# Filler products of TensorE taken out of the pass of keys and values, but for those ahead of the first mixing

## The edit

In `matrices` the one filler product of 256 columns ahead of the matrices of pairs 1 to 7 is no longer issued; the 24 of pair 0 stay. In `mix` the two of 256 columns ahead of the even tiles 2 to 14 are no longer issued; the 6 of tile 0 stay. Nothing else differs, and no result of a removed product was read.

```diff
@@ matrices(p)
                 wait(pe, s_bd, p - 1)
-                fill(PS[:, MATS[p % 2], 2 * P:4 * P], 24 if p == 0 else 1)
+                if p == 0:
+                    fill(PS[:, MATS[0], 2 * P:4 * P], 24)
                 pe.wait_ge(s_w1i, p + 1)
@@ mix(n)
                 o = PS[:, MIX[n % 3], 0:2 * P]
-                if n % 2 == 0:
-                    fill(o, 6 if n == 0 else 2)
+                if n == 0:
+                    fill(o, 6)
                 if n == 0:
                     pe.wait_ge(s_cj, 1)
```

## What the kernel has to compute

```python
# layers 0 and 1: w = weights[subjects]
x = x + einsum('bct,bcd->bdt', x, w0[subj]) + bias[subj][:, :, None]
x = x + einsum('bct,bcd->bdt', x, w1[subj])
# layer 2: q, k normed and rotated, k and v stored at their positions in the pool,
# the pool gathered by the block table, then a window of 128 keys
q, k, v = x @ Wq.T, x @ Wk.T, x @ Wv.T
k_blocks = k_blocks.at[blk, :, off, :].set(k); v_blocks = v_blocks.at[blk, :, off, :].set(v)
x = x + softmax(mask(q @ k_all.T * SCALE)) @ v_all @ Wo.T
# layer 3: each linear is x @ W + (x @ A[subj]) @ B[subj]
x = x + down(silu(gate(x)) * up(x))
```

## Where the time went without the edit

| | |
|---|---|
| median of 3 runs | 420.39 us (420.16 to 424.45) |
| profiled execution, own time | 424.34 us |
| profiled execution, span | 422.2 us |
| mean granted TensorE clock | 0.976 of full |
| PE busy | 395.0 us (94%) |
| VectorE busy | 249.2 us (59%) |
| ScalarE busy | 196.8 us (47%) |
| GpSimd busy | 169.2 us (40%) |
| filler products in all, L1234 | 106, 26.0 us busy |

### Profiler output for the unedited kernel

One profiled execution on the slowest core, in us unless ns is written; L12 is line 12 of the kernel. 1 busy time (PEld: TensorE's weight loads), 2 busy tenths in 40 slices (PEclk: granted clock), 3 DMA queues, 4 the chain that ended last, 5 costly groups with the idle time before them and its releaser, 6 DMA issues.

```text
span 422.2 us, 9121 instructions
## 1 busy us (share of the span) xinstructions
PE 395.0 (94%) x3610; PEld 312.3 (74%) x3610; DVE 249.2 (59%) x545; ACT 196.8 (47%) x580; POOL 169.2 (40%) x165
## 2 busy tenths in 40 slices
PE   5799989678888999999999999999999999999996
PEld 4577768447557877787888788778878787778884
DVE  5448659687875755675764456468455535443334
ACT  1345355836745644646653545456454646321212
POOL 5777301778556756755754255555000000000000
PEclk9779799989999999999999999999999999999999
DMA  5728468322222032222222121223000000100001
GB/s 149 238 82 284 163 195 273 75 78 66 62 55 78 22 84 70 52 58 78 80 86 62 32 69 34 64 56 90 9 18 2 0 2 2 51 1 0 2 0 50
DMA packets 21623, 30.28 MB, mean 72 GB/s; under 512 B 8085, under 2 KB 16861, under 8 KB 21581
## 3 DMA queue, kind: packets, MB, share of 16 engines
q1 hardware_dynamic: 13664, 15.91, 12.3%
q0 software_dynamic: 7456, 12.97, 11.0%
q10 hardware_dynamic: 460, 0.83, 0.7%
HBM read 31.29 MB, written 4.85 MB: 86 GB/s over the span
## 4 chain that ended last, share of the span: by engine, by line
PE 77%; DVE 9%; issue 5%; DMA 4%; ACT 2%; POOL 2%; DVEq 0%; POOLq 0%; ACTq 0%
PE PS L1434 16%; PE PS L1435 15%; PE PS L1436 15%; PE PS L1226 8%; PE PS L1282 4%; PE PS L1373 4%; PE PS L1427 3%; DVE PEXP L1008 3%; PE PS L1269 3%; PE PS L1418 2%; PE PS L1234 2%; PE PS L1420 2%; DMA k_new<-KVN 2%; DMA WSEL<-in_layers,SIDX 1%; PE PS L1267 1%
## 5 line engine op out<-in xcount | busy, mean ns | idle before, releaser
L426 POOL DMA_INDIRECT KV<-k_new,NIDX x64 | 69.9, 1092 | 77.1 <-DMA KV<-in_kvpool,OIDX 31.8
L418 POOL DMA_INDIRECT KV<-in_kvpool,OIDX x64 | 65.5, 1024 | 34.6 <-issue 18.3
L1434 PE MATMUL PS<-XH,WH 128*128 128x512 f32 x144 | 59.2, 411 | 1.9 <-DVE GA L1046 0.7
L1046 DVE SCALAR_TENSOR_TENSOR GA<-TH,PS 128x512 f32<-128x512 f32 x32 | 22.0, 687 | 64.1 <-ACT TH L590 64.1
L1435 PE MATMUL PS<-XR,WH 128*128 128x512 f32 x144 | 56.3, 391 | 0.0
L1436 PE MATMUL PS<-XH,WR 128*128 128x512 f32 x144 | 56.2, 391 | 0.0
L554 ACT ACTIVATE PEXP<-PS,NMX 128x160 f32<-128x160 f32 x128 | 48.5, 400 | 16.1 <-DVE NMX L997 16.1
L590 ACT ACTIVATE TH<-PS 128x512 f32<-128x512 f32 x32 | 19.1, 598 | 60.7 <-PE PS L1436 60.7
L596 ACT ACTIVATE HH<-HF 128x512 fp32r<-128x512 f32 x31 | 19.6, 632 | 54.3 <-DVE HF L1053 54.3
L1434 PE MATMUL PS<-HH,WH 128*128 128x512 f32 (+1 forms) x97 | 39.1, 404 | 0.0
L1435 PE MATMUL PS<-HR,WH 128*128 128x512 f32 (+1 forms) x97 | 37.8, 390 | 0.0
(11 more groups left out here) (205 smaller groups left out, 808.4 us busy)
## 6 DMA issues: line engine op xcount, KB each, us to landing
WRAW<-in_wmlp SPq DMA_DIRECT2D x6, 576.0 KB, 5.3
MASK<-keys_seen SPq DMA_DIRECT2D x64, 40.0 KB
X<-in_x SPq DMA_DIRECT2D x4, 512.0 KB, 5.6
k_new<-KVN SPq DMA_DIRECT2D x8, 256.0 KB, 3.1
out<-QT SPq DMA_DIRECT2D x8, 256.0 KB, 2.4
KV<-k_new,NIDX POOLq DMA_INDIRECT x80, 2.7
KV<-in_kvpool,OIDX POOLq DMA_INDIRECT x64, 3.0
WRAW<-in_wmlp SPq DMA_DIRECT2D x1, 832.0 KB, 5.7
```

The costliest lines, as they stand in the source:

```text
L418: g.indirect_dma_start(KV0[k % SQ][:, j, :], None, kvpool, bass.IndirectOffsetOnAxis(OIDX[:, QB * k + j:QB * k + j + 1], 0)).then_inc(s_ol ...
L426: g.indirect_dma_start(KV0[k % SQ][:, j, :], None, knew, bass.IndirectOffsetOnAxis(NIDX[:, QB * k + j:QB * k + j + 1], 0), bounds_check=NT ...
L1046: v.scalar_tensor_tensor(GA[:], TH[:], 1.0, PS[:, 0, :], ALU.add, ALU.mult).then_inc(s_ga, 1)
L1434: mm(o, wh, high, start=start, stop=False)
```

## A guess before measuring

The prediction took TensorE to bound the kernel between about 16 and 60 us. Fillers worth 3.4 us, less 0.4 us for shared DMA queues, left 3.0 us off 420.4, so 417.4 us, range 414.0 to 421.5.

## On the chip

The edit saved 0.67% of the run time.

The changed kernel takes 419.4 us in the median of 13 runs (418.69 to 421.47); the kernel before takes 423.32 us in the median of 13 runs taken with it (419.47 to 424.79). The ratio is 0.9933 with a 95% interval of 0.9904 to 0.9962, which is 2.8 us gained (1.6 to 4.0). The medians lie 3.9 us apart and the means 2.9, because the 13 runs of the kernel before fall into two groups, five at 419.5 to 420.4 us and eight at 423.0 to 424.8. The traced execution took 419.49 us against 424.34 us before.

What follows compares the result with a forecast made beforehand.

Steps and rivals of the forecast that it cites:

- its sum for the fillers: In the pass of keys and values, the removed fillers were to give back 3.4 us of TensorE time in all.
- the level that it started from: The whole kernel before the change was taken to run 420.4 us.
- That TensorE bounds the pass: Between about 16 and 60 us TensorE was said to be busy without a gap while VectorE and ScalarE wait.
- that the gain rides along to the end: All 3.4 us should reach the last store of new keys; the gathers behind it and the queries only move earlier.
- The price of a filler: At full clock, two fillers ahead of a mixing hold TensorE 0.31 us, one ahead of the matrices 0.20 us.
- four pairs and four singles at full clock: Ahead of mixings and matrices in the pass, four of each kind at full clock were to give 2.0 us.
- the 0.54 us for the two behind the owner rows: After the small products of the owner rows, a pair of fillers at half clock was said to cost 0.54 us.
- The three fillers ahead of 27 us: Early in the pass, three fillers at half clock were priced at 0.27 us each, 0.8 us together.
- The 0.4 us taken off for the DMA queues: At the last store of new keys, sharing queues with the weights might stretch its 6.50 us; 0.4 us deducted.
- The prediction's rival: Two more 7 us half-clock stretches would cost about 3.5 us each, ending at 424 us; unlikely, slower by over 1%: 0.10.
- forecast gain of 3.0 us: For the whole kernel, 3.0 us of 420.4 were to be gained, after the deduction for the store.

## Looking back

### Why the prediction was right in direction and wrong in its terms

**Main cause.** The gain comes from TensorE's own time ahead of the last store of new keys, where TensorE is busy without a gap. Sixteen of the 21 fillers lay behind the first keys and values, on the chain, and gave about 2.0 us: the stretch that is at full clock in both kernels shrank from 13.61 to 12.64 us for nine of them. In the traced executions 1.35 us more came from the clock: it stayed at half for 3.4 us instead of 6.8 us behind the owner rows (the small products that find the owners of the pool's rows). Measured in all: ratio 0.9933, 2.8 us (1.6 to 4.0), to 419.4 us. The step of the prediction that failed is its sum for the fillers, 3.4 us, where they gave about 2.0; beside it the clock, which it had as a risk of loss, and the level that it started from were wrong.

**That TensorE bounds the pass, and that the gain rides along to the end: right.** From the first to the last products of keys and values the pass takes 33.11 us for 36.41. Behind it the last store, the gathers and the attention only move: from the first products of the MLP on the chain to the end it is 295.2 us after (122.11 to 417.3) and 295.3 us before (126.89 to 422.2). Their rows, in the kernel before and in the changed one:

```profile
126.89 0.47 PE PS L1434
```

```profile
122.11 0.47 PE PS L1435
```

**The price of a filler: mis-sized, and the step that failed.** The prediction read 0.31 us for two and 0.20 us for one from the start of the filler to the start of the next product. Behind the eight products of keys and values a filler starts 1.83 us after their start (28.78 to 30.61), and an fp32 product without fillers 1.92 us after it (28.75 to 30.67), so that distance held 0.09 us that the next product spends in any case. The right reading is from one group of eight products to the next, with and without: three pairs took 12.64 us for 13.61, nine fillers for 0.97 us, 0.108 us each. With three times the fillers the same three pairs took 15.58 us, 18 more for 1.97 us, 0.109 us each. The chain of the kernel before already said so, with 0.22 us for two and 0.11 for one at full clock and 0.43 for two at half:

```profile
25.86 0.43 PE PS L1234 x2
...
28.36 0.11 PE PS L1234
...
30.77 0.22 PE PS L1234 x2
```

The Trainium skill, TensorE: Matmul & The Clock Gate, section "Wait — 56ns, not 53.3ns?", says that back-to-back products start N ÷ 2.4 GHz and about 2.5 ns apart at full clock, an estimate of 0.109 us for 256 columns. The trace agrees with its 0.108 and 0.109 us.

So what the prediction took for 2.0 us, four pairs and four singles at full clock, was 1.3 us (12 x 0.108), and the 0.54 us for the two behind the owner rows were about 0.43, as for the two at 25.86 us (the four late fillers taken out alone gave 0.63 us, two of them at full clock; beside the shorter stretch at half clock they gave 0.46).

**The three fillers ahead of 27 us, put at 0.8 us: partly hidden.** The one ahead of the small mixing-matrix products gave nothing, since the product of the key rows behind it now waits for VectorE:

```profile
22.11 0.36 PE L1226 MATMUL PS<-C,KEY 64*128 64x64 f32 x1 [0.47 <-DVE KEY L808]
22.40 3.78 PE L1283 MATMUL PS<-WQKV,XT 128*128 128x256 f32 x8
```

In this row of the changed kernel TensorE idles 0.47 us for VectorE's KEY and begins keys and values at 22.4 us, not earlier than before (22.1). From there to the second pair only 0.35 us came back in this trace, for two fillers at half clock and one at full. This stretch varies most: 6.54 to 6.88 us in the three other traces of the kernel before, 5.84 in the second of the changed one. Together the fillers' own time was 0.35 + 0.97 + 0.63 = 1.95 us where the prediction had 3.4.

**The 0.4 us taken off for the DMA queues: did not come.** The last store landed 5.88 us after its start, not later than the 6.50 before, and the first product with the second tile's rows came another 0.5 us earlier than the pass alone would give (27.9 us behind the last keys and values, for 28.4). Other traces of the kernel before have 27.9 to 28.2 us there, so these 0.5 us may be the spread.

**The clock, feared as a loss: in the traces it was a gain.** The prediction's rival was that without fillers TensorE would be granted 1.2 GHz for longer. The traces show the opposite. Four traces of the kernel before and the one with only the late fillers out show 6.8 us at half clock behind the owner rows; two of the changed kernel and the one with only the early fillers out show 3.4 us. That is worth 1.35 to 1.5 us: from the fifth to the seventh pair 13.98 us before, 13.35 us with the late fillers out and the long stretch, 12.00 us with the short one, and 12.46 us with the short one and the late fillers still in. Over all timed runs no such gain shows in the mean clock: 0.978 in 13 runs of the changed kernel, 0.980 in 25 of the kernel before. What goes with the length is where the small products of the owner rows end. The last of them, in the kernel before and in the changed one, and then all traces:

```profile
47.08 0.23 PE L1308 MATMUL PS<-FB,E 64*64 64x32 bf16 x1
```

```profile
46.08 0.20 PE L1309 MATMUL PS<-FB,E 64*64 64x32 bf16 x1
```

| kernel | last owner product starts | clock falls | at half clock |
|---|---|---|---|
| before, four traces | 46.97 to 47.79 | at 46.6 to 48.1, within 0.4 us | 6.8 us |
| only late fillers out | 47.24 | 46.8 | 6.8 us |
| changed, two traces | 46.08 and 45.67 | 47.4 and 46.3 | 3.4 us |
| only early fillers out | 45.94 | 46.9 | 3.4 us |
| three times the fillers | 49.01 | 50.3 | 3.4 us |

Where their last one starts 0.6 us or more ahead of the fall, and dense products have begun again, the stretch is short; where it starts within 0.4 us of it, before or after, the stretch is long. The change brings them forward by 1 us, since the fillers ahead of them are gone, and not the fall: that comes 30.7 us after the clock's first fall both in the kernel before (16.4 and 47.1 us) and in the changed one (16.7 and 47.4 us). The kernel with three times the fillers has the short stretch too, so it is not the missing fillers as such. That the owner products cause the fall is shown: with dense products between them the clock stays at 1.00 from 44 to 56 us in both kernels. That their end sets the length fits nine traces, but it is an argument: it was not tested by moving them alone.

**What stays open.** 11 of 25 runs of the kernel before took 418.8 to 420.5 us at a clock of 0.982 to 0.984, and 11 of 13 of the changed kernel 418.7 to 419.9 us at 0.977 to 0.983. Between these the difference is about 1 us, less than the 2.0 us of the fillers. Their mean clock fits that: 0.984 of a span of 418 us is, as an estimate, 13 us at half clock, where the first trace of the kernel before has 20.5 us and 0.980 in the changed kernel is 17 us. So those runs of the kernel before probably paid less for half clock, at places that no trace caught. Whether they too have the short stretch behind the owner rows is not known, and so it stays open how much of the 2.8 us, beyond the fillers' own time, the change gives through the clock. The traced executions differ by 4.9 us: 3.3 in the pass, 0.5 until the second tile's rows, 1.3 for a stretch near 88 us that only some executions have (39.9 us from the first product with the second tile's rows to the MLP's first products with it, 38.6 us in an execution of the kernel before without), less 0.3 by which the changed kernel's first keys and values began later. That the forecast gain of 3.0 us lies near the 2.8 measured is luck: in the traces a sum too large by 1.4 us and a clock gain of 1.35 us that it did not have cancel. It was also set on a level of 420.4 us from three runs; with more runs the kernel before lay at 423.3 us and the changed one at 419.4, 2.0 us above the 417.4 forecast.

### What to carry to other kernels

Price a filler from repeated group to repeated group, with fillers counted, and not from its own start to the next start: a filler starts sooner behind an fp32 group than the next fp32 product would, and here that made 0.22 us look like 0.31. Where the engine is busy without a gap, fillers cost their full time, and they are worth it only if a trace shows that they move a fall or a rise of the clock to the kernel's gain. A drop of the mean granted clock says little until the stretch is placed: 3.4 us at half clock cost 1.3 us near 88 us, behind TensorE's wait for gathered rows, and nothing near 77 us, ahead of it, where the wait took them up. And take more than three runs of a kernel whose times fall into groups: here the median moved by 2.9 us with the number of runs.

### What the runs showed of the hardware

The clock fell although TensorE's records show it busy without a gap: 22 bf16 products of 32 columns over 2.9 us (43.3 to 46.2 us in the changed kernel) were followed by a fall to half at 47.4 us, and two dense products of 256 columns between each two of them and the next prevented it. With the fillers tripled the first stretch at half clock lasted 6.8 us (16.2 to 23.0) in the one trace taken; in the ten other traces, with one and two per place or none, it lasted 10.2 us.
